# Zeroing the non-last edges of layers 2 and 3 by a product on GpSimd instead of a mask term on TensorE

### What is the reference?

```python
h = jnp.maximum(_layernorm(x, axis=-1), 0.0)
xn = _bn(h, g0, be0)
h = _bn(relu(gcn_conv(xn, src, dst, edge_weight, W1, b1)), g1, be1)                  # layer 1
h = _bn(relu(graph_conv(h, src, dst, edge_weight, Wrel2, brel2, Wroot2)), g2, be2)   # layer 2
h = _bn(relu(graph_conv(h, src, dst, edge_weight, Wrel3, brel3, Wroot3)), g3, be3)   # layer 3
return x + h

def graph_conv(x, src, dst, ew, Wrel, brel, Wroot):
    agg = segment_sum(ew[:, None] * x[src], dst, num_segments=n)
    return agg @ Wrel + brel + x @ Wroot
# _bn takes mean and variance over all 100000 nodes
```

### What does the change do?

In layers 2 and 3 the mask row is no longer loaded and its product is gone from TensorE. A row of ones (last edge) and zeros is written once at the start, and for each chunk it is loaded onto all 128 partitions, 128 x 512 bf16. GpSimd multiplies the relu output by it in place, one 128 x 512 block at a time (two in layer 2, one in layer 3 for each chunk). VectorE's statistics and the store wait for that product. Layer 1 keeps its mask. The preparation has one more VectorE copy, one more memset and two more small stores.

```diff
@@ edge_layer
-            mk = mask_rows
+            lm = ph.sb("ed_last", [C, slots, CW], BF)
+            in_l, masked = ph.slots("ed_in_last", slots), ph.slots("ed_masked", slots)
...
             def load_dst(eng, i, j):
                 k = i * slots + j
                 eng.dma_start(hd_in[:, j, :, :], hd[n - 1][k]).then_inc(in_c[j], 16)
-                eng.dma_start(mk[0:1, j, :], by_chunk(r_neg_edge)[k]).then_inc(in_c[j], 16)
+
+            def load_last(eng, i, j):
+                eng.dma_start(lm[:, j, :], line(r_last, i * slots + j)).then_inc(in_l[j], 16)
...
                 def store_dst(i, j):
-                    if n == 3 and j == 0:
-                        return
-                    wait_use(sp, rl_d[j], i, mb)
-                    sp.dma_start(hd[n][i * slots + j], ho_d[:, j if n == 2 else 0, :, :]).then_inc(sto_d[j], 16)
+                    wait_use(sp, masked[j], i, mb)
+                    if n == 2 or j == 1:
+                        sp.dma_start(hd[n][i * slots + j], ho_d[:, j if n == 2 else 0, :, :]).then_inc(sto_d[j], 16)
+                    if inside(i + 1, j):
+                        load_last(sp, i + 1, j)
...
             def gpsimd(pool):
+                behind = l_dst + 1
+
+                def gather(k):
+                    i, j = divmod(k, slots)
+                    wait_use(pool, tu[j], i - 1, ks)
+                    pool.sem_inc(gate, 1)
+                    for g in range(EG):
+                        t = k * EG + g
+                        pool.indirect_dma_start(tg[:, j, g, :], None, tab[n - 1][:, :],
+                                                bass.IndirectOffsetOnAxis(ap=pos_c[:, t:t + 1], axis=0)).then_inc(gat[j], 16)
+
+                def keep_last(k):
+                    i, j = divmod(k, slots)
+                    wait_use(pool, in_l[j], i, 16)
+                    for m in range(mb):
+                        wait_use(pool, rl_d[j], i, mb, m + 1)
+                        pool.sem_inc(gate, 1)
+                        pool.tensor_tensor(dst_out(i, j, m), dst_out(i, j, m), lm[:, j, :], ALU.mult).then_inc(masked[j], 1)
+
                 def end():
-                    for k in range(EC):
...
+                    for k in range(EC + behind):
+                        if k < EC:
+                            gather(k)
+                        if k >= behind:
+                            keep_last(k - behind)
...
                 def dst(i, j):
                     i1, j1 = before(i, j, 1, slots)
-                    wait_use(pe, in_c[j], i, 32)
                     if n == 3:
+                        wait_use(pe, in_c[j], i, 16)
                         wait_use(pe, scn[j], i, kb)
...
-                        pe.matmul(o, ones_row[:, :], mk[:, j, :], start=n != 2, stop=False, skip_group_check=n == 2)
...
                 def statistics(i, j):
                     for m in range(mb):
-                        wait_use(dve, rl_d[j], i, mb, m + 1)
+                        wait_use(dve, masked[j], i, mb, m + 1)
                         dve.sem_inc(gate_d, 1)
                         dve.bn_stats(stats[:, m, edge_group(i, j), :], dst_out(i, j, m)).then_inc(st_d[j], 1)
```

More of the change, by code:

```diff
@@ L246, in build @@
     r_rs = dram("row_rsqrt_deg_dst", (E,))
+    r_last = dram("row_last", (EP,), BF)
     r_neg_edge = dram("row_neg_edge", (EP,), BF)
@@ L265, in build @@
         ident = sb("ident", [128, 128])
-        ones_row = sb("ones_row", [128, 128], BF)
-        mask_rows = sb("mask_rows", [128, ES, CW], BF)
         wroot = [None, None, None, None]
@@ L304, in build @@
         wroot[2], wfold[1] = front_sb("wroot2", [C, 2, H1]), front_sb("w1_fold", [C, 1, H1])
+        ones_row = front_sb("ones_row", [128, 128], BF)
+        mask_rows = front_sb("mask_rows", [128, ES, CW], BF)
         moments = front_sb("moments0", [C, TC])
@@ L312, in build @@
         stood = [0] * ES
-        STEPS, CONSTANTS = 28, 12
+        STEPS, CONSTANTS = 29, 13
         def prepare_edges(ph):
@@ L336, in prepare_edges @@
             neg, same_row = ph.sb("neg_edge", [PS, TS], BF), ph.sb("same_row", [PS, TS], U8)
+            last_row = ph.sb("last_row", [PS, TS], BF)
             sidx = ph.sb("out_node", [PS, TS], I32)
@@ L339, in prepare_edges @@
             pad_b, pad_m = ph.sb("pad_zero", [1, EP - E], U8), ph.sb("pad_mask", [1, EP - E], BF)
+            pad_l = ph.sb("pad_last", [1, EP - E], BF)
             last_node, pair = ph.sb("last_node", [1, EC], I32), ph.sb("pair", [1, EC], I32)
@@ L378, in behind_load @@
                         sp.dma_start(pad(r_same), pad_b[:, :]).then_inc(ob, 16)
+                        sp.dma_start(pad(r_last), pad_l[:, :]).then_inc(ob, 16)
                         sp.dma_start(pad(r_neg_edge), pad_m[:, :]).then_inc(ob, 16)
@@ L392, in behind_load @@
                     if tile == 15:
-                        sp.wait_ge(ob, 16 * 10)
+                        sp.wait_ge(ob, 16 * 11)
                         rows_of(sp, rows_i[:, 2, :, :], r_out, rows_back)
@@ L396, in behind_load @@
                         sp.dma_start(flat(r_same), same_row[:, :]).then_inc(ob, 16)
+                        sp.dma_start(flat(r_last), last_row[:, :]).then_inc(ob, 16)
                         sp.dma_start(flat(r_neg_edge), neg[:, :]).then_inc(ob, 16)
@@ L400, in end @@
                     sp.wait_ge(rows_back, 16 * 6)
-                    sp.wait_ge(ob, 16 * 12)
+                    sp.wait_ge(ob, 16 * 14)
                 return behind_load, end
@@ L429, in gpsimd @@
                 pool.memset(pad_b[:, :], 0).then_inc(cst, 1)
+                pool.memset(pad_l[:, :], 0.0).then_inc(cst, 1)
                 pool.memset(pad_m[:, :], MASK).then_inc(cst, 1)
@@ L521, in behind_scales @@
                         link(dve.tensor_scalar(neg[:, :], last[:, :], -MASK, MASK, ALU.mult, ALU.add))
+                        link(dve.tensor_copy(last_row[:, :], last[:, :]))
                         assert done[0] == STEPS
@@ L1318, in edge_layer @@
             BS, BD, BT, BG, BW = 3, 5, 7, 2, (2, 7)
+            inside = lambda i, j: not isinstance(i, int) or i * slots + j < EC
             def load_source(eng, i, j):
@@ L1334, in sync @@
                     load_dst(sp, 0, j)
+                for j in range(slots):
+                    load_last(sp, 0, j)
                 def store_source(i, j):
@@ L1362, in gpsimd @@
             def gpsimd(pool):
-                def end():
-                    for k in range(EC):
[L1365 to L1371, removed]
+                behind = l_dst + 1
[14 more added lines that the diff above has]
+                        pool.tensor_tensor(dst_out(i, j, m), dst_out(i, j, m), lm[:, j, :], ALU.mult).then_inc(masked[j], 1)
+                def end():
+                    for k in range(EC + behind):
[3 more added lines that the diff above has]
+                            keep_last(k - behind)
                 return slots, [], end
@@ L1444, in dst @@
                         for t, (a, b) in enumerate(terms):
-                            ins = pe.matmul(o, a, b, start=False, stop=t == len(terms) - 1, skip_group_check=n == 2)
+                            ins = pe.matmul(o, a, b, start=n == 3 and t == 0, stop=t == len(terms) - 1, skip_group_check=n == 2)
                         ins.then_inc(mm_d[j], 1)
@@ L1547, in scalar @@
             def scalar(act):
-                inside = lambda i, j: not isinstance(i, int) or i * slots + j < EC
                 def load_rows(i, j):
@@ L1635, in hd_top @@
                     i1, j1 = before(i, j, 1, slots)
-                    wait_use(act, in_c[j], i, 32)
+                    wait_use(act, in_c[j], i, 16)
                     wait_use(act, mm_d[j1], i1, mb)
```

### What does the profiler show before the change?

The page is one execution under the profiler, slowest core; times in us unless marked ns, Lnnn a source line. Parts: engine busy times, 40 slices in busy tenths (PEclk is TensorE's granted clock), DMA queues, the critical chain, the costliest instruction groups (busy, mean ns, idle before and its releaser), DMA issues. The chain is left out here.

```text
span 3297.6 us, 52225 instructions
## 1 busy us (share of the span) xinstructions
PE 2797.2 (85%) x12641; PEld 1990.5 (60%) x12641; DVE 2644.6 (80%) x5725; ACT 2362.6 (72%) x4169; POOL 1387.6 (42%) x1207
## 2 busy tenths in 40 slices
PE   4666499999998899999999999799999998545552
PEld 4666355555554677777777777666666665434432
DVE  8998399999997888888888899789999999433332
ACT  6999377777775788888888888667777777333331
POOL 2766666666651321111111220244333330376575
PEclk9999799999998999999999999899999999555555
DMA  7999499999996899999999999689999998999997
GB/s 260 343 344 324 147 357 357 357 366 364 361 342 262 288 351 359 359 364 361 361 362 359 364 363 331 234 307 356 357 355 357 356 356 297 331 362 372 380 364 221
DMA packets 333187, 1105.54 MB, mean 335 GB/s; under 512 B 55578, under 2 KB 100238, under 8 KB 283934
## 3 DMA queue, kind: packets, MB, share of 16 engines
q1 hardware_dynamic: 213440, 909.25, 74.4%
q10 hardware_dynamic: 56638, 118.97, 9.9%
q0 software_dynamic: 63008, 76.21, 9.8%
HBM read 599.13 MB, written 498.21 MB: 333 GB/s over the span
## 5 line engine op out<-in xcount | busy, mean ns | idle before, releaser
L1370 POOL DMA_INDIRECT l_ed_gathered<-agg_rows,pos_cols x392 | 463.2, 1182 | 1269.6 <-PE l_ps L1382 660.2
L1249 DVE TENSOR_TENSOR dense_tiles<-dense_tiles,l_dn_top 128x512 fp32r<-128x512 f32 x784 | 493.9, 684 | 120.4 <-ACT l_dn_top L1217 118.8
L1190 PE MATMUL l_ps<-l_dn_top,wroot_top 128*128 128x512 f32 x1176 | 482.4, 410 | 27.0 <-DVE dense_tiles L1249 13.9
L1190 PE MATMUL l_ps<-l_dn_top,wroot_rest 128*128 128x512 f32 x1176 | 466.6, 397 | 0.0
L1190 PE MATMUL l_ps<-dense_tiles,wroot_top 128*128 128x512 f32 x1176 | 466.1, 396 | 0.0
L1217 ACT ACTIVATE l_dn_top<-dense_tiles 128x512 fp32r<-128x512 f32 x784 | 447.8, 623 | 22.0 <-PEq L94 22.0
L830 PE MATMUL l_ps<-l_dn_columns,w_fold 128*128 128x512 f32 x784 | 378.5, 605 | 0.0
L1204 ACT ACTIVATE l_dn_ho<-l_ps,bias_fold 128x512 f32<-128x512 f32 x392 | 267.5, 684 | 122.2 <-PE l_ps L1190 121.2
L1839 PE MATMUL out_ps<-ident,dense_tiles 128*128 128x128 f32 x784 | 185.3, 415 | 183.5 <-ACT dense_tiles L1826 183.4
L686 ACT ACTIVATE norm_ln_ho<-norm_ln_x,norm_ln_nbias,norm_ln_rstd 128x128 f32<-128x128 f32 x784 | 302.4, 479 | 27.0 <-DVE norm_ln_nbias L635 27.0
L1855 DVE TENSOR_TENSOR out_od_ot<-out_ps,x_tiles 128x512 f32<-128x512 f32 x196 | 134.7, 691 | 230.3 <-PE out_ps L1839 223.5
(11 more groups left out here) (254 smaller groups left out, 6367.7 us busy)
## 6 DMA issues: line engine op xcount, KB each, us to landing
h_dense<-l_dn_ho SPq DMA_DIRECT2D x188, 1024.0 KB, 10.3
dense_tiles<-h_dense SPq DMA_DIRECT2D x188, 1024.0 KB, 8.9
l_dn_rows<-h_rows SPq DMA_DIRECT2D x98, 520.0 KB, 6.7
h_rows<-norm_ln_ho SPq DMA_DIRECT2D x97, 520.0 KB, 4.2
h_dst<-l_ed_ho SPq DMA_DIRECT2D x98, 512.0 KB, 10.5
norm_ln_x<-in_x SPq DMA_DIRECT2D x97, 512.0 KB, 5.3
x_tiles<-in_x SPq DMA_DIRECT2D x97, 512.0 KB, 14.5
out<-out_od_ot SPq DMA_DIRECT2D x97, 512.0 KB, 12.7
```

Source lines behind the costliest of these rows:

```text
L1190: ins = pe.matmul(o, a, b, start=t == 0, stop=t == len(terms) - 1)
L1249: dve.tensor_tensor(rest[:, j, k, cc], hi[:, j, k, cc], top[:, j % 2, k, cc].bitcast(FP), ALU.subtract).then_inc(spl[j], 1)
L1370: pool.indirect_dma_start(tg[:, j, g, :], None, tab[n - 1][:, :], bass.IndirectOffsetOnAxis(ap=pos_c[:, t:t + 1], axis=0)).then_inc(gat[j] ...
```

### How long did it take before?

| what | value |
|---|---|
| time, median of 3 runs | 3296.64 us (3294.55 to 3299.46) |
| the profiled execution: its own time, its span | 3299.45 us, 3297.6 us |
| busy over the span: TensorE, VectorE, ScalarE, GpSimd | 85%, 80%, 72%, 42% |
| layer 2, 1200 to 1500 us: TensorE, VectorE, ScalarE, GpSimd busy | 299.84, 268.88, 254.30, 58.36 us |
| the same: granted clock, DMA share, GB/s | 1.00, 1.00, 359 |
| layer 3, 2200 to 2500 us: TensorE, VectorE, ScalarE, GpSimd busy | 298.82, 278.54, 239.85, 122.55 us |
| the same: granted clock, DMA share, GB/s | 1.00, 0.99, 354 |
| mask products of layers 2 and 3 | 147 in the trace, 389 ns each at the median |
| gathers of layers 2 and 3 (GpSimd) | 392, 1182 ns each |

### What did the forecast say?

TensorE was taken to set the pace of layers 2 and 3. The 3297 us before, plus 155 us lost in layer 2 and 290 us in layer 3, gave about 3740 us, range 3640 to 3850.

### Did it help?

The kernel now needs 17.2% more time.

| | before | after |
|---|---|---|
| time, median | 3296.92 us (8 runs) | 3865.2 us (8 runs) |
| ratio, 95% interval | | 1.1718 [1.1703, 1.1733] |
| span of the profiled execution | 3297.6 us | 3856.7 us |
| layer 2, from statistics to statistics | 1045.0 us | 1271.5 us |
| layer 3, likewise | 707.8 us | 1036.2 us |

The change made the kernel slower by 568 us. (The profiled execution of the kernel after took 3858.7 us, 6.5 us less than the median, so what follows from its trace adds up to 559 us.) The layers are bounded by the starts of the operation that closes a layer's statistics, in the timeline of VectorE. These are its rows in the kernel after; the same operation started at 1046.14, 2091.15 and 2798.99 us before.

What follows compares the result with a forecast made beforehand.

Steps and rivals of the forecast that it cites:

- the chain of waits: Layers 2 and 3: GpSimd's product follows four gathers, delaying VectorE's in-order work and so TensorE's next product; 3.7 and 6.6 us lost.
- TensorE sets the pace, and removing the mask products gives back 34 us.: Layers 2 and 3: TensorE busy throughout; removal alone saves 0.46 and 0.23 us a round, about 34 us in all.
- Layer 2 loses 3.2 us a round, 155 us.: Layer 2: 3.7 us lost to the late product, 0.46 won on TensorE; 3.2 us a round, 48 times, 155 us.
- 3.7: Layer 2, per round: us lost as TensorE's next chunk product starts at 1534.9 instead of 1531.2.
- 0.46 us less: Layer 2, per round: TensorE's saving from two removed mask products, each holding up the next by about 0.23 us.
- Layer 3 loses 6 us a round, 290 us.: Layer 3: VectorE's scan ends late for TensorE's next product; taken as 6 us a round, 48 times, 290 us.
- the forecast's 6.4: Layer 3, per round: 6.6 us lost to the late scan against 0.2 us won on TensorE.
- Taking 6.4 down to 6: Layer 3, per round: allowance that the last gather's 2.05 us may shrink when DMA is less loaded.
- A clock that falls with the idle time adds: TensorE: its clock falling with new idle time would add to the forecast; no size was given.
- 6.6: Layer 3, per round: us lost as VectorE's scan ends at 2426.5, where TensorE's product now starts at 2419.85.
- The load of 128 KB a chunk is hidden.: Layers 2 and 3: the added load, 0.36 us a chunk at 359 GB/s, is hidden in the longer rounds.
- The way to the other side: Misread slack absorbs VectorE's late start, products hide behind dense work, TensorE's 34 us remain: 3263 us; faster by over 0.2%: 0.05.

### Why the prediction missed the size and had the mechanism

The forecast was 3740 us, range 3640 to 3850; measured were 3865.2 us. The direction and the chain of waits were right. The steps that failed are TensorE's clock, which the sum put at nothing, and the saving on TensorE, which it put at 34 us.

The main cause of the slowdown is the place of GpSimd's product. It stands in GpSimd's program behind the four gathers that the same round releases, so it starts some 7 us after the relu that it waits for is written (1618.6 against 1625.8 us in a round of layer 2, 2713.3 against 2720.8 us in one of layer 3), and VectorE, which runs in order, waits for it ahead of work that TensorE's next destination product (the one over the rows of a chunk's destinations) needs. With GpSimd's product moved ahead of the gathers and nothing else changed the kernel took 3326 us, so 539 of 568 us are due to that order. With the wait on VectorE moved behind its scans instead, and GpSimd as in the change, it took 3371 us. Either link alone undoes most of the loss.

Point by point:

- "TensorE sets the pace, and removing the mask products gives back 34 us." Wrong in size. Without mask product, without GpSimd's product and without its load the kernel took 3283 us, 11 us less than before. In the steady part of layer 2 the gain was next to nothing: 0.46 us a round less work, 0.44 us a round more waiting for ScalarE to empty a PSUM tile. A TensorE with no visible idle time was taken for one whose every microsecond counts.
- "Layer 2 loses 3.2 us a round, 155 us." Measured 226.5 us, 4.7 a round. The chain was right, from the last gather to the subtraction that TensorE waits for: from a round's first gather to the destination product it took 3.9 us longer than before (mean of 36 rounds), where the forecast had 3.7. What it had wrong is the rest of the round, from the destination product to the next gather: 1.2 us longer, where the forecast had 0.46 us less. There the products behind the idle time started every 0.43 us instead of 0.23 us, at a granted clock of 0.50.
- "Layer 3 loses 6 us a round, 290 us." Measured 328.3 us, 6.8 a round. Two effects that the forecast's 6.4 did not have nearly cancel, so that 6.4 is near by luck: in the rounds shown the gathers took 4.75 us from first to last instead of 6.3, since DMA was less loaded (226 GB/s instead of 354), and four products behind the idle time took 3.37 us instead of 1.88. That the load of DMA is the reason is argued, not shown. Taking 6.4 down to 6 counted the first and not the second.
- "A clock that falls with the idle time adds", named and left at zero in the sum. This is the step that failed most. The part of a round behind TensorE's idle time grew by 1.2 us in layer 2 and 1.5 us in layer 3; times 48 that is some 130 us, an estimate that puts all of this growth down to the clock. With some of the idle time filled by unused products TensorE did more work and the kernel took 3780 us, 85 us less; its granted clock rose from 0.89 to 0.99 in layer 3 and from 0.92 to 0.98 in layer 2. So at least these 85 us are the clock's. Other errors partly cancel, so that the forecast was no more than 125 us low: of the 34 us saved on TensorE 23 did not come, while in layer 3 the way from the first gather to the destination product grew by 5.5 us a round and not by 6.6. The Trainium skill, page "TensorE: Matmul & The Clock Gate", section "Part 1: The HAM clock gate", says that the array falls to 1.2 GHz after idling and that activity releases it; the trace agrees, with a granted clock of 0.95 during 5.3 us of idle time and 0.55 in the products right behind it.
- "The load of 128 KB a chunk is hidden." Right within the noise: with the product ahead of the gathers, leaving out all but the first loads of each layer changed 3326 us to 3321 us.
- The way to the other side, the product hidden behind dense work, did not come about in this order, and in the better order the kernel was still some 30 us slower than before. The product itself, without the loads, accounts for 37 us against the kernel that has neither. In layer 3 it holds VectorE up there too, by 1.40 us in a round; how it costs time in layer 2 was not separated.

### What carries over to other kernels?

Work handed to an engine with little to do runs where its program puts it: look up in the timeline what that engine does at that moment, and what the waiting engine has standing behind the wait. Add up the loop from one use to the next, not the busy times, and before a removal is counted as gain, see whether another engine's wait takes it up. If the loop leaves TensorE idle in each round as it did here (3.5 to 5.3 us), put the next products into the sum at the lower clock.

### What did the runs show of the hardware?

GpSimd's 128x512 product took 1.17 us with VectorE idle and 3.44 us when it started beside four two-input subtractions of VectorE. It ended 1.03 us after the last of the four, so it waited for the whole unbroken run of 2.48 us, and not only for the one under way. Where it came later in such a run, with one or three subtractions still to end, it took 1.42 and 2.32 us and ended 1.03 and 1.04 us after the last. The Trainium skill, page "SBUF — State Buffer", section "SBUF: two separate sides", says that a VectorE operation with two inputs in SBUF and a GpSimd operation that reads SBUF shut each other out: whichever starts first holds the shared ports until it is done. The trace agrees and goes further, to the operations that follow without a gap.

It also went the other way. In the changed kernel seven of VectorE's 784 subtractions on the dense tiles began while a product was on record as under way, and six of them took 1.64 to 1.67 us; a run of four with such a one in it took 3.44 us instead of 2.48:

```profile
2252.26 3.44 DVE L1256 TENSOR_TENSOR dense_tiles<-dense_tiles,l_dn_top 128x512 fp32r<-128x512 f32 x4
2253.81 2.90 POOL L1397 TENSOR_TENSOR l_ed_ho<-l_ed_ho,l_ed_last 128x512 f32<-128x512 f32 x2 [19.26 <-issue]
```

This was rare, so the mean of VectorE's subtractions hardly moved (684 and 689 ns). What decides which of the two engines gets its turn in the middle of a run is not shown.

Adding work can make a kernel faster: 3 unused products a chunk in layer 2 and 5 in layer 3 took 85 us off, since the products behind them then ran at the full clock: four that had taken 3.37 us took 1.98 us.
